# Spreading the lead of a row-maximum pipeline differently over the first 40 steps of an attention loop

**Profiler page.** The page is one execution under the profiler, slowest core; times in us unless marked ns, Lnnn a source line. Parts: engine busy times, 40 slices in busy tenths (PEclk is TensorE's granted clock), DMA queues, the critical chain, the costliest instruction groups (busy, mean ns, idle before and its releaser), DMA issues. The chain is left out here.

```text
span 1639.5 us, 23717 instructions
## 1 busy us (share of the span) xinstructions
PE 1527.9 (93%) x7633; PEld 645.6 (39%) x7633; DVE 1095.3 (67%) x1530; ACT 1216.5 (74%) x1519; POOL 1304.7 (80%) x1085
## 2 busy tenths in 40 slices
PE   6987846999999999999999999999999999999998
PEld 5984412333333333333333333333333333333333
DVE  7108855777777777777777777766676767787622
ACT  2322322788888888888888888888888888888883
POOL 1005429787899999999999999988889899997766
PEclk9998977999999999999999999999999999999999
DMA  3003543111112111222122223222222221100112
GB/s 126 0 1 107 169 155 100 36 42 56 55 56 61 56 55 59 63 61 58 59 70 62 64 66 97 76 76 75 69 64 76 76 62 55 30 14 14 33 39 58
DMA packets 98454, 104.56 MB, mean 64 GB/s; under 512 B 35936, under 2 KB 75936, under 8 KB 97824
## 3 DMA queue, kind: packets, MB, share of 16 engines
q1 hardware_dynamic: 98336, 103.12, 20.8%
HBM read 82.53 MB, written 20.57 MB: 63 GB/s over the span
## 5 line engine op out<-in xcount | busy, mean ns | idle before, releaser
L904 DVE TENSOR_REDUCE tops<-mx_ps 128x2 f32<-128x1024 f32 x512 | 625.4, 1222 | 341.9 <-PE mx_ps L1003 340.9
L875 POOL TENSOR_TENSOR sum_hi<-sum_hi,probs 128x512 f32<-128x512 f32 x448 | 575.2, 1284 | 54.7 <-ACT probs L1176 40.3
L1176 ACT ACTIVATE probs<-s_ps 128x1024 f32<-128x1024 f32 x512 | 497.6, 1022 | 152.0 <-PE s_ps L1024 92.3
L1204 ACT ACTIVATE s_ps<-shift_t 128x1024 f32<-128x1024 f32 x510 | 515.4, 1024 | 45.6 <-DVE y L951 21.1
L1036 PE MATMUL av<-probs,v_sb 128*64 128x512 f32 x2048 | 492.4, 602 | 0.0
L1024 PE MATMUL s_ps<-q_s,k_s 64*128 64x512 f32 x2048 | 489.2, 596 | 1.9 <-ACT s_ps L1204 1.9
L1003 PE MATMUL mx_ps<-k_hi,q_hi 64*128 64x512 f32 x1024 | 293.6, 570 | 18.8 <-DVE tops L904 17.6
L932 DVE TENSOR_TENSOR sum_ps<-probs,sum_ps 128x512 f32<-128x512 f32 x416 | 287.2, 690 | 35.4 <-ACT probs L1176 16.1
L1024 PEld LDWEIGHTS s_ps<-q_s,k_s 64*128 64x128 f32 x2048 | 180.7, 185 | 156.4 <-ACT s_ps L1204 111.0
L1036 PEld LDWEIGHTS av<-probs,v_sb 128*64 128x64 f32 x2048 | 133.0, 137 | 249.8 <-issue 232.9
L1003 PEld LDWEIGHTS mx_ps<-k_hi,q_hi 64*128 64x128 f32 x1024 | 95.9, 184 | 338.6 <-DVE tops L904 232.4
(11 more groups left out here) (111 smaller groups left out, 1104.0 us busy)
## 6 DMA issues: line engine op xcount, KB each, us to landing
xc<-x2t_dram SPq DMA_DIRECT2D x60, 512.0 KB, 4.1
xv_c<-xv_dram SPq DMA_DIRECT2D x64, 320.0 KB, 4.4
shift_t<-shift_dram SPq DMA_DIRECT2D x29, 512.0 KB, 4.4
xv_dram<-tok_sb SPq DMA_DIRECT2D x32, 160.0 KB, 1.8
x_sb<-x SPq DMA_DIRECT2D x4, 1024.0 KB, 7.6
x_dram<-x_sb SPq DMA_DIRECT2D x8, 512.0 KB, 5.3
x2t_dram<-xn_t SPq DMA_DIRECT2D x8, 512.0 KB, 3.8
x<-x_dram SPq DMA_DIRECT2D x32, 128.0 KB, 3.5
```

The costliest lines, as they stand in the source:

```text
L875: e.tensor_tensor(a, a0, x, ALU.add).then_inc(hi_added, 1)
L904: v.tensor_reduce(tops[:, u % 2, i, c, :], mx_ps[:], AX.X, ALU.max).then_inc(mx_free, 1)
L1176: a(probs[g % PBUF][:], s_pair[pair_of(g)][:], ACT.Exp, scale=SCALE).then_inc(exp_done, 2)
L1204: a(s_pair[pair_of(g)][:], shift_t[u % 2][:].bitcast(F32), ACT.Copy).then_inc(seed_in, 1)
```

**Timings so far.**

| | before |
|---|---|
| median of 3 runs | 1641.85 us (1640.84 to 1643.76) |
| the profiled execution: time, span | 1641.85 us, 1639.5 us |
| PE busy | 1527.9 us, 93% |
| POOL, ACT, DVE busy | 80%, 74%, 67% |
| granted clock, mean | 0.978 |
| steps 0 to 39 on PE | 274.9 to 389.5 us of the span |

**Computes.**

```python
x = x + rnn(layernorm(x))        # h = tanh(xi_t + h @ Wh.T + b), 2048 steps
x = x + ffn(layernorm(x))

# ffn: attention with gated experts, h = 8 heads, dh = 64, e = 5 experts, 2 chosen of 5
q = (x @ Wq).reshape(b, t, h, dh).transpose(0, 2, 1, 3)
k = (x @ Wk).reshape(b, t, h, dh).transpose(0, 2, 1, 3)
gl_v = (x @ Ws).reshape(b, t, h, e)
wv = _topk_mask(gl_v, SEL) * jax.nn.sigmoid(gl_v)
v = jnp.einsum('bthe,btek->bhtk', wv, jnp.einsum('btd,edk->btek', x, Wv))
scores = jnp.einsum('bhid,bhjd->bhij', q * scale, k)
probs = jax.nn.softmax(scores, axis=-1)
attn = jnp.einsum('bhij,bhjd->bihd', probs, v)
out = jnp.einsum('bthe,bthk,ekd->btd', _topk_mask((x @ Wd).reshape(b, t, h, e), SEL), attn, Wo)
```

**Patch.** The table AHEAD of blocks that hold a third maximum (blocks 0, 2, 16, 18, 20, 22, 32 and 34) goes. `lead(g)` gives instead how many maxima beyond step g's own have been done: it rises by one with the steps 1, 3, 5 and 7, that is in the blocks 0, 2, 4 and 6, and by one more at steps 16, 24, 32 and 40, that is in the blocks 14, 22, 30 and 38. After step 40 it is eight, as before. In each block TensorE and VectorE now do the maxima of step g before the scores (VectorE: before the row sums) and those of step g + 1 after them. So the blocks 0, 2, 4 and 6 have two maxima in a row before the scores and one after; the blocks 14, 22, 30 and 38 have one before and two in a row after, ahead of what lies beside. The number of maxima stays the same, and nothing else is changed.

```diff
-AHEAD = (0, 2, 16, 18, 20, 22, 32, 34)
-
-
-def maxima_before(g):
-
-    return min(UNIT + g + sum(a < g for a in AHEAD), STEPS)
+def lead(g):
+
+    return (min(g, 8) + 1) // 2 + min(max(g - 8, 0) // 8, 4)
 
 
 def maxima_in(g):
 
-    return range(maxima_before(g), maxima_before(g + BLOCK))
+    lo, hi = (x + lead(x) for x in (g, g + 1))
+    return range(min(UNIT + lo, STEPS), min(UNIT + hi, STEPS))
...
@@ VectorE
-                    ahead = maxima_in(g) if g < STEPS else ()
-                    for m in ahead[0:1]:
+                    for m in maxima_in(g) if g < STEPS else ():
                         maximum(m)
                     for step in range(max(g - BLOCK, 0), g):
                         add_low(step)
-                    for m in ahead[1:]:
+                    for m in maxima_in(g + 1) if g < STEPS else ():
                         maximum(m)
...
@@ TensorE
-                    ahead = maxima_in(g)
-                    for m in ahead[0:1]:
+                    for m in maxima_in(g):
                         maximum(m)
                     for step in (g, g + 1):
                         scores(step)
-                    for m in ahead[1:2]:
+                    for m in maxima_in(g + 1):
                         maximum(m)
...
-                    for m in ahead[2:]:
-                        maximum(m)
```

**After the run.** New time over old: 1.0057, so slower.

| | before | after |
|---|---|---|
| median of 10 runs each | 1643.87 us | 1652.63 us |
| the profiled execution: time, span | 1641.85, 1639.5 us | 1648.76, 1646.9 us |
| steps 0 to 39 on TensorE | 114.58 us | 124.31 us |
| idle of TensorE in them | 4.90 us | 12.64 us |

The ratio is 1.0057, 95% interval 1.0037 to 1.0078: the change makes the kernel slower by 6 to 13 us. The profiled execution of after is not among the ten of its median; it is one of the shorter ones, and its part ahead of step 0 happened to be 2.05 us shorter than in that of before, so the spans differ by only 7.4 us. The stretch that the change touches grew by 9.73 us, and what lies behind it kept its length (1639.5 - 389.5 = 1250.0 us before, 1646.9 - 397.2 = 1249.7 us after).

The account below looks back on a forecast made before the run. TensorE's order was taken to bound steps 0 to 39. Added waits of 12.9 us less 6.5 us removed gave 1648.3 us; possible low clock, about 1.6 us each at one or two idles, made it 1649.5 us, range 1645.5 to 1655.

Parts of the forecast that it names:

- What bounds the stretch: Steps 0 to 39: TensorE's order bounds them, being busy nearly throughout, so a wait in its queue is paid in full.
- The waits added: Blocks 0, 2, 4, 6: 1.32 us idle each, 5.3 in all; blocks 14, 22, 30, 38: 1.9 us each, 7.6 in all.
- The waits removed: Block 12's shift wait with low clock, 3.8 us; maxima waits in blocks 20, 22 and between 0 and 2; 6.5 us total.
- The low clock behind the new waits: Blocks 14, 22, 30, 38: one or two of the four 1.9 us idles may lower the clock, about 1.6 us more each.
- The sum: Whole kernel: 12.9 us added less 6.5 removed, 6.4 us slower, 1648.3 us; with low clock 1649.5 us likeliest.
- The strongest way to the other side: TensorE: new idles only replace ScalarE waits or are made up; only the removed 6.5 us count, 1635.5 us; chance of faster 0.07.

**Why the prediction was right.**

Early pairs are the two maxima in a row before the scores in blocks 0, 2, 4 and 6; late pairs are the two in a row after the scores in blocks 14, 22, 30 and 38. The stretch is TensorE's work of steps 0 to 39, a block two of these steps, and the shift what is made of the maxima of a unit of 16 steps and spread by TensorE in block 12.

- **What bounds the stretch.** It said that TensorE's queue bounds steps 0 to 39 and that a wait put into it is paid in full. That held: the stretch grew from 114.58 to 124.31 us, TensorE's idle in it from 4.90 to 12.64 us, and nothing was made up behind it (1250.0 us before, 1249.7 after). The Trainium skill states in "TensorE: Matmul & The Clock Gate", section "Part 2: What happens when you issue a matmul", that matmuls stay in program order and only weight loads are pulled ahead; the trace agrees on the order: the products with v ran behind the waiting maximum in each of the late blocks, though in the kernel that has them ahead of it they ran at once, without a wait.
- **The waits added.** It expected 1.32 us at each of four early pairs and 1.9 us at each of four late ones. Measured: 1.32 us four times, and 1.78, 1.90, 1.78 and 1.90 us. Both sizes could be read from the trace of the kernel before: with a single buffer for the maxima, the second of a pair waits for one reduction (1.22 us) where VectorE was free, and for that behind two row sums (1.49 us) where it was not.
- **The waits removed.** It expected 4.9 us of idle and 1.6 us of low clock to go. The wait of 2.17 us for the shift and the three for maxima (1.32, 0.71 and 0.70 us) are gone, and block 12 fell from 9.18 to 5.46 us.
- **The low clock behind the new waits.** It spoke of one or two such stretches of about 1.6 us each but added only 1.2 us to its sum of 1648.3 to get 1649.5; one stretch gives 1649.9, two give 1651.5. The profiled execution had two, in which the products took 3.51 and 3.45 us instead of 1.94, so 1.6 and 1.5 us. This term was right in kind and taken too small. A term was missed beside it: the pair in block 0 falls where the clock is still low. Block 0 took 8.56 us instead of 7.43, with the same work and the same 1.32 us of idle, at a mean granted clock of 0.61 instead of 0.81. In the profiles of the change and of the two other kernels that had this pair, the block's scores took 3.62 us; in those of before and of the two without it, 2.99 to 3.22 us.
- **The sum.** It said +7.65 us over 1641.85, so 1649.5. Idle +7.7 us, low clock +2.6 us (1.1 + 1.6 + 1.5 - 1.6) and -0.6 us that no row was singled out for make the +9.7 us of the stretch; the medians of ten runs differ by 8.8 us. Of the 3.1 us between 1649.5 and the measured 1652.63, 2.0 us are that before itself came out at 1643.87 in more runs. The other 1.1 us are in the direction of the low clock taken too small, but the medians alone do not show their cause.
- **The strongest way to the other side**, that the new waits would only replace others or be made up, did not come about: before had only 4.90 us of idle in the stretch, all of it in the four waits named above. Its time for that case is also 0.1 us off: 1641.85 less 6.5 is 1635.4 us, not 1635.5.

The main cause: of each of the four late pairs the second maximum stands in TensorE's queue with nothing to fill the wait for the first one's reduction. That is 7.4 us of idle, and low clock behind two of them costs about 3 us more. With only these four extra maxima put behind the projections of blocks 16, 18, 32 and 34 instead, the kernel took 1640.87 us, 0.9987 (0.9976 to 0.9997) of the time before; before, run again beside it, took 1642.68 us. With the late pairs but with the other four extra maxima behind the projections of blocks 0, 2, 16 and 18 it took 1650.12 us, 1.0046 (1.0028 to 1.0064). With the same blocks and the same order on VectorE but the products of two steps moved between the two late maxima it took 1646.14 us, 1.0024 (1.0011 to 1.0037). The early half gives back what it costs: 5.3 us of waits and 1.1 us of clock against 3.8 us at the shift and 2.7 us at three waits for maxima. The gain at the shift is seen best with early pairs in blocks 4 and 6 alone and no late ones: the stretch took 112.28 us, 2.3 us less than before, though the median of 1641.06 us (0.9979 to 1.0006 of before) does not set it apart from before.

Behind step 39 nothing is made up in any of the six kernels: what lies there took 1249.7 to 1250.3 us in each profiled execution. What lies ahead of step 0, which no kernel changes, took 272.9 to 278.2 us, so the length of the stretch is a sharper measure of a change than the whole span.

How the 8.8 us divide between idle and clock over many runs is known only roughly. The mean granted clock over the whole span was 0.9746 in 11 executions of after, 0.9764 in 29 of before and 0.9763 in 12 of the kernel with the products between. A microsecond lost at half clock lowers that mean by about 0.0006 (one part in 1650), so the 0.0018 between before and after are, as an estimate, 3 us of low clock, give or take 1, which fits the 2.6 us of the two profiled executions. The figure includes the part ahead of step 0 and idle time at the low clock, and no kernel was run that keeps the idle and holds the clock.

**What to carry to other kernels.**

With one buffer between a producer in a full queue and its consumer, two productions in a row cost the consumer's whole turn, with whatever else the consumer does first; put independent work of that length between them, as projections or products of 1.94 us did here, or leave the extra one to a block that has such work. The even spread brought no gain of its own here: choose the blocks by what can stand beside the wait, and move it early only where a later wait is longer (here 2.17 us and the 1.6 us of low clock behind it). When idle goes into a full TensorE, add a term for the clock behind it and ask where the clock stands already.

**What the runs showed of the hardware.**

The low clock does not follow the length of the idle alone. Idles of 1.78 to 1.90 us at the late pairs were followed by products of 2.96 to 3.51 us in blocks 14 and 22 of the change and in blocks 22 and 30 of the kernel with only the late pairs, and by products of the usual 1.94 us in blocks 30 and 38, and 14 and 38; both idles of 2.17 us for the shift were followed by slow ones (3.37 and 3.54 us). The 16 idles of 1.32 us that stand alone, at full clock, in steps 2 to 39 of the six kernels were followed by work of the usual length. Several of them close together brought the low clock: ahead of step 0 the maxima of 0.5 us run one after the other with 1.32 us of idle before each, and in all six traces the clock fell within such a row of three. In before the maxima at 243.44 and 245.26 us took 0.50 us, the next one at 247.07 took 0.79 us, and the projection behind it 3.22 us instead of 1.94. The short idles that did no harm had scores, products or a projection on both sides of them. The Trainium skill says in "TensorE: Matmul & The Clock Gate", section "Part 1: The HAM clock gate (the "warmup" mystery)", that the chip watches activity in free-running windows, so that the same kernel differs from run to run by where its matmuls fall in them. By that rule idles of nearly the same size may differ in what follows, and these traces agree that far (4 of the 8 late pairs); they do not show the windows. Going by these eight, such an idle costs a certain 1.8 to 1.9 us and, with even chance, about 1.5 us more, which is why one execution can't size it.
